# An early-fusion attention and expert block on one core: attention by pairs of sequences in place of single sequences

## The chip, the core and the metric

The kernel runs on one core of a Trainium2 chip. A core has five engines that run side by side, each with its own list of instructions: TensorE (PE in the rows; its weight loads are PEld), VectorE (DVE), ScalarE (ACT), GpSimd (POOL) and SyncE (SP, which here only issues DMAs). They meet through semaphores. TensorE writes to PSUM, which has eight banks of 128 partitions; everything else lies in SBUF.

The metric is the device time of one execution in microseconds. Times of profiled stretches are counted from the first instruction.

## What is computed

64 samples, each an image of 3x96x96 and a text of 32 rows of 256 values. The image becomes 36 patch rows, a class row is put ahead, and with the text each sample is a sequence of 69 rows. All that follows is float32.

```python
h = tokens(x)                                   # 64 x 37 x 256: patches times W_lin, bias, class row, positions
h = concatenate([h, txt], axis=1)               # 64 x 69 x 256
h = h + attention(layernorm(h))                 # 16 heads of 16, low-rank q and kv
h = h + ffn(layernorm(h))                       # 8 experts, the best 2 of each row

def attention(x):
    q = heads(layernorm(x @ W_dq) @ W_uq)
    k, v = heads(layernorm(x @ W_dkv) @ W_ukv)
    scores = q @ k.T / 4 * tril(ones)
    scores = where(scores == 0, -inf, scores)
    return (softmax(scores) @ v).reshape(...) @ W_o.T
```

## The kernel before

Five blocks follow one another, each closed by a barrier of all engines: `front` (patch embedding, first layer norm, down projections to `c_t`), `attention`, `output` (`W_o`, residual, second layer norm, gate logits), then routing, and the experts (76 tiles of 128 rows). The change is in `attention`, with a few loads moved in routing and a clearing moved out of `front`.

`attention` takes one sequence at a time. Its 69 query rows are cut in nine slots of 8 rows; a slot of all 16 heads is 128 score rows. Even heads (half o = 0) and odd heads (o = 1) have 64 rows each, and a slot needs 24, 48 or 69 keys (`KEYS`), so a sequence's scores are one tile of 128 x 423 (`WIDTH`). Query and key weights are multiplied together ahead of time (`absorbed`), so that scores are a product over 64 compressed values: `c_t` in array rows 64 to 127, and `c_swap`, a copy with its halves exchanged, in rows 0 to 63. The work of one sequence, by engine:

- TensorE: `project` (queries times `absorbed`, L681 and L683), `scores` (L662), `values` (keys times `w_v`, L692), `turn` (transposes of the probabilities, nine, in three groups, L702), `times_v` (L715).
- ScalarE: copies what TensorE made to SBUF (`g_sb` L605, `v_sb` L629, `p_t` L615, `o_t` L642 and L644) and takes the exponential (L637).
- VectorE: masks (L756, L768), takes sums and maxima per slot (L762, L777), inverts (L773), subtracts the maximum (L781).
- GpSimd: multiplies by the inverse sum (L586).

The code is written out as steps: in step s the engines work on different sequences, `project` on s, `scores` and `values` on s - 2, exponential and sums on s - 3, `turn` and `times_v` on s - 5. The order in a step is written by hand on each engine. A matmul in float32 leaves two records in the trace, a transpose one.

The two halves of `scores` are written so, one head half per half of the array's rows, into the same half of the partitions of one bank:

```python
for o in range(2):
    half = slice(o * PROJ, (o + 1) * PROJ)                                # PROJ = 64
    mm = pe.matmul(ps_s[par][half, col:col + KEYS[k]], g_sb[buf][half, par, j, :, :]..., keys_of(b, o, KEYS[k]))
```

While attention runs, SP loads the expert weights `W3` and the first half of `w12` (`W12[0]`), 512 KB an expert each; the second half (`W12[1]`) is loaded at the start of routing from ScalarE's queue.

Of the kernel before, what the change touches and what calls it, by code (L numbers as in the profile page):

```python
# [25 lines left out]
P = 128  # L26
# [3 lines left out]
HEAD_ROWS = 5  # L30
# [19 lines left out]
REACH = S + SLOTS * ROWS  # L50
CHUNK = 4
# [5 lines left out]
HK = HID // P  # L57
TILES = (TOKENS * TOP - E) // P + E
# [57 lines left out]
def until_gate(nc, sb, ps, sem, env):  # L116

    with ExitStack() as ctx:
# [13 lines left out]
        p_t = [sb(ctx, f"p_t{n}", [S, SLOTS * P]) for n in range(2)]  # L132
# [63 lines left out]
def front(nc, sb, ps, sem, env):  # L196
# [4 lines left out]
    absorbed, w_v, w_o_sb, minus_half, o_t, v_sb, p_t, zero_rows, consts_ready = (  # L201
        env[n] for n in ("absorbed", "w_v", "w_o_sb", "minus_half", "o_t", "v_sb", "p_t", "zero_rows", "consts_ready"))
# [12 lines left out]
    with ExitStack() as ctx:  # L215
# [94 lines left out]
        def _(pool):  # L310
# [192 lines left out]
def attention(nc, sb, ps, sem, env):  # L503
# [3 lines left out]
    absorbed, w_v, c_t, c_swap, keys_in, o_t, v_sb, p_t, ident = (  # L507
        env[n] for n in ("absorbed", "w_v", "c_t", "c_swap", "keys_in", "o_t", "v_sb", "p_t", "ident"))
    with ExitStack() as ctx:
        g_sb = [sb(ctx, f"g_sb{n}", [P, 2, SLOTS, PAIRS, ROWS]) for n in range(2)]  # L510
        blocked = sb(ctx, "blocked", [P, WIDTH])
        key_rank = sb(ctx, "key_rank", [P, WIDTH], env["i32"])
        lane_i = sb(ctx, "lane_i", [P, 2], env["i32"])
        lane = sb(ctx, "lane", [P, 3])
        masked = sb(ctx, "masked", [P, WIDTH])
        probs = [*(env["store"][:, n * WIDTH:(n + 1) * WIDTH] for n in range(3)), sb(ctx, "probs3", [P, WIDTH])]
        row_max = sb(ctx, "row_max", [P, SLOTS])
        row_sum = sb(ctx, "row_sum", [P, SLOTS])
        inv_sum = [sb(ctx, f"inv_sum{n}", [P, SLOTS]) for n in range(2)]
        ps_s = [ps(ctx, f"ps_s{n}", [P, 512]) for n in range(2)]  # L520
        ps_g = [ps(ctx, f"ps_g{n}", [P, 512])[:, 0:2 * REACH].rearrange("p (h t) -> p h t", h=2) for n in range(2)]
        ps_pt = [ps(ctx, f"ps_pt{n}", [P, 512]) for n in range(2)]
        ps_vo = ps(ctx, "ps_vo", [P, 2, 512])
        ps_v = ps_vo[0:S, :, 0:P]
        ps_o = ps_vo[:, 1, D:D + DK * SLOTS * ROWS].rearrange("p (u q) -> p u q", u=DK)

        ranks_made, lanes_made, blocked_made = sem("ranks_made"), sem("lanes_made"), sem("blocked_made")
        g_done, g_copied = sem("g_done"), sem("g_copied")
# [7 lines left out]
        ALL = BATCH + 6  # L536
        block = ctx.enter_context(nc.Block())

        def run(eng, body):
            for s in range(ALL):  # L540
                body(s, s % 4, lambda k: 0 <= s - k < BATCH)

        def by_slot(tile, k):

            return tile[:, OFFSETS[k]:OFFSETS[k] + 3 * KEYS[k]].rearrange("p (j c) -> p j c", j=3)

        @block.sync
        def _(sp):
# [4 lines left out]

            for c in range(3, BATCH // CHUNK):
                if c >= 4:

                    sp.wait_ge(scores_done, (c - 3) * CHUNK)
                    load_swapped(sp, env, c)
                if c < 3 + E:
                    e = c - 3  # L560
                    sp.dma_start(W3[:, e * HK * D:(e + 1) * HK * D].rearrange("p (c d) -> p c d", c=HK),
                                 env["w3"][e].rearrange("(c p) d -> p c d", p=P)).then_inc(early_in, 16)
                    sp.dma_start(env["W12"][0][:, e * 2 * HID:(e + 1) * 2 * HID],
                                 env["w12"][e, 0:P, :]).then_inc(early_in, 16)
            sp.wait_ge(early_in, 16 * E * 2)
# [3 lines left out]
        @block.gpsimd  # L569
        def _(pool):  # L570
            pool.iota(lane_i[:, 0:1], pattern=[[0, 1]], base=0, channel_multiplier=1).then_inc(ranks_made, 1)
            for k in range(3):

                pool.iota(by_slot(key_rank, k), pattern=[[-ROWS, 3], [1, KEYS[k]]], base=-3 * ROWS * k,
                          channel_multiplier=0).then_inc(ranks_made, 1)

            def body(s, quarter, active):
                par = quarter % 2
                if active(3):

                    b = s - 3
                    inverted = b + 1 if isinstance(b, int) else pool.to_reg(b + 1)
                    pool.wait_ge(inv_done, inverted)
                    x = probs[(quarter - 3) % 4]
                    for k in range(3):
                        last = pool.tensor_tensor(  # L586
                            by_slot(x, k), by_slot(x, k),
                            inv_sum[1 - par][:, 3 * k:3 * k + 3].unsqueeze(2).to_broadcast([P, 3, KEYS[k]]), ALU.mult)
                    last.then_inc(probs_ready, 1)

            run(pool, body)

        @block.scalar
        def _(act):
            def body(s, quarter, active):
                par = quarter % 2

                def copy_projected(k):
                    act.wait_ge(g_done, s + 1)
                    if k == 0 and par == 0:  # L600

                        after(act, scores_done, s - 2)
                    h = 4 * par + 2 * k
                    for a in range(2):
                        last = act.activation(  # L605
                            g_sb[quarter // 2][:, a, :, h:h + 2, :].rearrange("p j h q -> p h j q"),
                            ps_g[k][:, :, a * S:a * S + SLOTS * ROWS].rearrange("p h (j q) -> p h j q", q=ROWS), ACT.Copy)
                    last.then_inc(g_copied, 1)

                def copy_turned(k):  # L610
                    b = s - 5
                    act.wait_ge(pt_done, 3 * b + k + 1)
                    if k == 0:
                        after(act, o_done, b - 1)
                    act.activation(p_t[b % 2][0:KEYS[k], 3 * k * P:(3 * k + 3) * P],  # L615
                                   ps_pt[(b + k) % 2][0:KEYS[k], 0:3 * P], ACT.Copy).then_inc(pt_copied, 1)

                if active(5):
                    copy_turned(0)
                    copy_turned(1)  # L620
                if active(0):
                    copy_projected(0)
                    copy_projected(1)
                if active(2):
                    b = s - 2
                    act.wait_ge(v_done, b + 1)

                    after(act, o_done, b - 3)
                    act.activation(v_sb[b % 4][:, :, 0:4:3, :].rearrange("p (k g) i d -> p k g i d", k=2),  # L629
                                   ps_v.rearrange("p k (g i d) -> p k g i d", i=2, d=DH), ACT.Copy).then_inc(v_copied, 1)  # L630
                if active(5):
                    copy_turned(2)
                if active(3):
                    b = s - 3
                    act.wait_ge(shifted, b + 1)
                    x = probs[b % 4]
                    act.activation(x[:, :], x[:, :], ACT.Exp, scale=float(DH) ** -0.5).then_inc(exp_done, 1)  # L637
                if active(5):
                    b = s - 5
                    act.wait_ge(o_done, b + 1)  # L640
                    at = (2 * BODY_TILES + b // SPLIT) * P + b % SPLIT * HEAD_ROWS
                    act.activation(o_t[:, :, at:at + HEAD_ROWS], ps_o[:, :, 0:HEAD_ROWS], ACT.Copy)  # L642
                    by_kind = o_t[:, :, 0:2 * BODY_TILES * P].rearrange("p u (g b r) -> p u g b r", g=2, r=BODY)
                    act.activation(by_kind[:, :, :, b, :], ps_o[:, :, HEAD_ROWS:S].rearrange("p u (g r) -> p u g r", g=2),  # L644
                                   ACT.Copy).then_inc(o_copied, 1)
            run(act, body)

        @block.tensor
        def _(pe):
            def body(s, quarter, active):  # L650
                par = quarter % 2

                def scores():
                    b, buf = s - 2, (quarter - 2) % 4 // 2
                    pe.wait_ge(g_copied, s * 2 - 2 if b % 2 else s * 2)
                    after(pe, masked_done, b - 1)
# [10 lines left out]
                def keys_of(b, o, width):  # L667

                    if o:
                        return c_t[PROJ:P, b * S:b * S + width]  # L670
                    at = b % CHUNK * S
                    return c_swap[0:PROJ, b // CHUNK % 4, at:at + width]

                def project():
                    if s % CHUNK == 0:
# [716 lines left out]
```

## Time and profile before

| | us |
|---|---|
| median of 3 runs | 901.79 (901.31 to 904.79) |
| the profiled execution: its time | 898.2 |
| its span, first to last instruction | 896.4 |
| front, 0 to 94 | 94 |
| attention, 94 to 362 | 268 |
| output, 362 to 410 | 48 |
| routing, 410 to 464 | 54 |
| experts, 464 to the end | 432 |

| engine | busy us | share of the span |
|---|---|---|
| TensorE | 837.6 | 93% |
| ScalarE | 518.7 | 58% |
| VectorE | 463.9 | 52% |
| GpSimd | 416.1 | 46% |

The share of an engine is a mean over stages with different limits, so a stage has to be read by itself: what runs in one of its steps, and who waits for whom. A busy TensorE counts the time in which at least one matmul is under way, also while parts of the array stand empty.

### The profile page before, as it was taken

Reading aid. Unit: us, or ns where it says so; the run is one execution under the profiler, and the core shown is the slowest. Engines: PE = TensorE matmul, PEld = TensorE weight load, DVE = VectorE, ACT = ScalarE, POOL = GpSimd, SP = SyncE. Lnnn points to the kernel's source line nnn. Section 1 sums busy time; section 2 is a strip of 40 time slices with the busy share of each in tenths; the row PEclk is TensorE's granted clock in tenths of the full one; section 3 lists DMA queues with packets and bytes.
Section 4 is the critical chain, followed back from the end, with each engine's and each line's share of the span. In section 5 each row is a group of like instructions: output and inputs, shape, how many; then the busy total and the mean of one; then the engine's idle time right before and its main releaser. Section 6 shows DMA issues by size and latency. Waiting matters only on the chain.

```text
span 896.4 us, 27255 instructions
## 1 busy us (share of the span) xinstructions
PE 837.6 (93%) x9693; PEld 743.9 (83%) x9694; DVE 463.9 (52%) x1716; ACT 518.7 (58%) x1365; POOL 416.1 (46%) x561
## 2 busy tenths in 40 slices
PE   6999799999999998990979999999999999999994
PEld 5998688888788886750979999999999999999994
DVE  4665598988988887577632222222222222222221
ACT  2565577888888886462655555555555555555550
POOL 3343233323323233341025666666667666666653
PEclk9999799999999999895559999999999999999998
DMA  9440131231000000366012333332323333232332
GB/s 312 129 112 1 49 109 57 64 102 56 16 10 22 4 3 4 127 219 253 1 31 43 49 49 48 48 48 48 49 46 52 49 49 50 44 53 48 48 42 24
DMA packets 44092, 57.55 MB, mean 64 GB/s; under 512 B 7744, under 2 KB 37056, under 8 KB 44000
## 3 DMA queue, kind: packets, MB, share of 16 engines
q0 software_dynamic: 17024, 20.25, 14.6%
q1 hardware_dynamic: 23072, 29.50, 10.3%
q10 hardware_dynamic: 3904, 6.56, 2.1%
q8 instruction: 59, 0.97, 0.4%
q14 instruction: 33, 0.27, 0.1%
HBM read 34.60 MB, written 19.41 MB: 60 GB/s over the span
## 4 chain that ended last, share of the span: by engine, by line
PE 49%; DVE 2%; DMA 2%; issue 1%; POOL 0%; DVEq 0%; POOLq 0%
PE ps_h L1311 30%; PE ps_y L1320 14%; PE ps_h L1288 3%; PE ps_xt_moe L1301 2%; DMA out<-y_sb,dest 1%; DMA x_in<-normed_rows,source_i 0%; POOL out L1073 0%; PE ps_h L1279 0%; DVE running L1125 0%; POOL prob_in L1059 0%; DVE at_row L1158 0%; PE ps_h L1280 0%; DVE work L1139 0%; DVE work L1102 0%; DVE first L1104 0%
## 5 line engine op out<-in xcount | busy, mean ns | idle before, releaser
L1311 PE MATMUL ps_h<-x_t,w_tile 128*128 128x128 f32 x2432 | 285.0, 276 | 0.0
L1311 PEld LDWEIGHTS ps_h<-x_t,w_tile 128*128 128x128 f32 x2432 | 278.7, 193 | 0.1
L1205 DVE TENSOR_TENSOR hidden_t<-gated,ps_h 128x512 f32<-128x512 f32 x76 | 52.2, 687 | 248.2 <-PE ps_h L1311 248.2
L1253 ACT ACTIVATE w_tile<-W 128x1024 f32 x152 | 152.4, 1049 | 24.8 <-issue 24.7
L1320 PE MATMUL ps_y<-W,hidden_t 128*128 x608 | 143.7, 379 | 0.0
L1073 POOL DMA_INDIRECT out<-y_sb,dest x76 | 123.3, 1623 | 31.7 <-issue 28.3
L1247 ACT ACTIVATE x_t<-ps_xt_moe 128x256 f32<-128x256 f32 x76 | 29.2, 384 | 177.0 <-PE ps_xt_moe L1301 177.0
L586 POOL TENSOR_TENSOR store<-store,inv_sum 128x72 f32<-128x72 f32 x144 | 57.9, 430 | 141.4 <-DVE inv_sum L773 141.4
L1059 POOL DMA_INDIRECT prob_in<-prob_rows,prob_at x76 | 77.1, 1014 | 92.1 <-DVE weight L1214 81.7
L1320 PEld LDWEIGHTS ps_y<-W,hidden_t 128*128 128x128 f32 x608 | 109.8, 190 | 11.8
L1029 POOL DMA_INDIRECT x_in<-normed_rows,source x74 | 78.8, 1064 | 25.8 <-issue 22.1
L615 ACT ACTIVATE p_t<-ps_pt 24x384 f32<-24x384 f32 (+2 forms) x192 | 86.6, 481 | 4.6 <-PE ps_pt L702 1.4
L662 PE MATMUL ps_s<-c_swap,g_sb 64*64 64x24 f32 (+2 forms) x1152 | 82.4, 221 | 0.0
L662 PE MATMUL ps_s<-c_t,g_sb 64*64 64x24 f32 (+2 forms) x1152 | 82.4, 221 | 0.0
L662 PEld LDWEIGHTS ps_s<-c_swap,g_sb 64*64 64x64 f32 x1152 | 73.1, 136 | 11.0 <-ACT g_sb L605 9.9
L662 PEld LDWEIGHTS ps_s<-c_t,g_sb 64*64 64x64 f32 x1152 | 73.1, 136 | 0.0
L702 PE MATMUL ps_pt<-ident,store 128*69 128x128 f32 (+2 forms) x432 | 65.9, 280 | 2.4 <-POOL store L586 1.3
L605 ACT ACTIVATE g_sb<-ps_g 128x144 f32<-128x144 f32 x256 | 53.6, 295 | 17.0 <-PE ps_g L683 17.0
L702 PEld LDWEIGHTS ps_pt<-ident,store 128*69 128x69 f32 (+2 forms) x432 | 39.3, 112 | 17.8 <-issue 7.4
L1218 DVE TENSOR_SCALAR y_sb<-ps_y,weight 128x256 f32<-128x256 f32 x76 | 36.8, 484 | 33.4 <-PE ps_y L1320 19.7
L756 DVE SCALAR_TENSOR_TENSOR masked<-ps_s,blocked 128x423 f32<-128x423 f32 x64 | 38.2, 597 | 29.3 <-PE ps_s L662 29.3
L497 PE MATMUL ps_emb<-W,W 128*128 128x256 f32 x228 | 52.8, 382 | 0.0
(169 smaller groups left out, 1412.5 us busy)
## 6 DMA issues: line engine op xcount, KB each, us to landing
W<-w SPq DMA_DIRECT2D x16, 512.0 KB, 4.8
W<-patches SPq DMA_DIRECT2D x19, 384.0 KB, 6.2
out<-store SPq DMA_DIRECT2D x35, 128.0 KB, 1.8
normed_rows<-store SPq DMA_DIRECT2D x35, 128.0 KB, 1.7
W<-w ACTq DMA_DIRECT2D x8, 512.0 KB, 7.4
c_swap<-c_t SPq DMA_DIRECT2D x32, 69.8 KB, 2.1
rows<-txt ACTq DMA_DIRECT2D x3, 512.0 KB, 17.8
prob_in<-prob_rows,prob_at POOLq DMA_INDIRECT x76, 2.4
```

What stands on the lines that cost most here:

```text
L497: mm = pe.matmul(ps_emb[m % 2], patch_sb[m % LOADS][:, k, :], w_lin_sb[:, k, :], start=(k == 0), stop=(k == FK - 1))
L586: last = pool.tensor_tensor(by_slot(x, k), by_slot(x, k), inv_sum[1 - par][:, 3 * k:3 * k + 3].unsqueeze(2).to_broadcast([P, 3, KEYS[k]]), ...
L605: last = act.activation(g_sb[quarter // 2][:, a, :, h:h + 2, :].rearrange("p j h q -> p h j q"), ps_g[k][:, :, a * S:a * S + SLOTS * ROWS] ...
L615: act.activation(p_t[b % 2][0:KEYS[k], 3 * k * P:(3 * k + 3) * P], ps_pt[(b + k) % 2][0:KEYS[k], 0:3 * P], ACT.Copy).then_inc(pt_copied, 1)
L662: mm = pe.matmul(ps_s[par][half, col:col + KEYS[k]], g_sb[buf][half, par, j, :, :].rearrange("p h q -> p (h q)"), keys_of(b, o, KEYS[k]), ...
L702: mm = pe.transpose(ps_pt[(b + k) % 2][0:KEYS[k], j * P:(j + 1) * P], probs[b % 4][:, at:at + KEYS[k]], ident[:, :])
L1029: pool.indirect_dma_start(out=x_in[par][:, :], out_offset=None, in_=normed_rows[:, :], in_offset=bass.IndirectOffsetOnAxis(ap=index, axis= ...
L1059: pool.indirect_dma_start(out=prob_in[par][:, :], out_offset=None, in_=prob_rows[:, :], in_offset=bass.IndirectOffsetOnAxis(ap=prob_at[par ...
L1073: pool.indirect_dma_start(out=out[:, :], out_offset=bass.IndirectOffsetOnAxis(ap=dest[par][:, 0:1], axis=0), in_=y_sb[par][:, :], in_offse ...
L1253: last = act.activation(w_tile[par][:, k, :], W12[k][:, bass.ds(expert * (2 * HID), 2 * HID)], ACT.Copy)
L1311: mm = pe.matmul(ps_h[1 - par][:, half, c * P:(c + 1) * P], w_tile[1 - par][:, k, half * HID + c * P:half * HID + (c + 1) * P], x_t[1 - pa ...
L1320: mm = pe.matmul(ps_y[par][:, 0:D], hidden_t[par][:, c, :], W3[:, bass.ds(down_expert * (HK * D) + c * D, D)], start=(c == 0), stop=(c == ...
```

## The change

A step of `attention` takes two sequences, i = 0 and 1; there are 32 such pairs and 36 steps in place of 64 sequences and 70 steps. `scores` puts sequence i into columns 64 i to 64 i + 63 of the array (and so into these partitions) and head half o into bank o. All four quarters of the array have a matmul in a slot. The score tile is 128 x 2 x 423, partition by sequence and head, and mask, sums, maxima, subtraction, exponential and the multiplication run over both halves in one instruction. Transposes are 18 a pair in six groups, two of three in each of two PSUM banks by turns (`ring`), with `times_v`'s sums using the same two banks. `values` shares its banks with `project`. The stages are one step closer: `scores` one step behind `project`, exponential and sums two, `turn` and `values` three, `times_v` four.

`p_t` doubles in size and lies at the end of `W12[0]`. Five of its eight loads therefore move to the start of routing, and all thirteen `W12` loads of routing are issued by SP, ahead of the store of `prob_rows`. The clearing of `p_t` moves from `front` to the start of `attention`, on GpSimd. `c_swap` is reloaded after `values` in place of `scores`.

```diff
-        ps_s = [ps(ctx, f"ps_s{n}", [P, 512]) for n in range(2)]
-        ps_pt = [ps(ctx, f"ps_pt{n}", [P, 512]) for n in range(2)]
+        ps_s = [ps(ctx, f"ps_s{n}", [P, 2, 512]) for n in range(2)]
+        ps_gv = ps(ctx, "ps_gv", [P, 2, 512])
+        ring = [ps(ctx, f"ring{n}", [P, 512]) for n in range(2)]
...
-            for n in range(2):
-                pool.memset(p_t[n][:, :], 0.0).then_inc(consts_ready, 1)
...
+            for n in range(2):
+                pool.memset(p_t[n], 0.0).then_inc(pt_cleared, 1)
...
                 def scores():
...
-                        for o in range(2):
+                        for i, o in ((0, 0), (1, 1), (1, 0), (0, 1)):
                             half = slice(o * PROJ, (o + 1) * PROJ)
-                            mm = pe.matmul(ps_s[par][half, col:col + KEYS[k]],
-                                           g_sb[buf][half, par, j, :, :].rearrange("p h q -> p (h q)"),
-                                           keys_of(b, o, KEYS[k]), start=True, stop=True)
+                            mm = pe.matmul(ps_s[m % 2][i * PROJ:(i + 1) * PROJ, o, col:col + KEYS[k]],
+                                           g_sb[m % 2][half, i, j, :, :].rearrange("p h q -> p (h q)"),
+                                           keys_of(2 * m + i, o, KEYS[k]), start=True, stop=True)
...
+                def turn(r):
+                    m, (o, k) = s - 3, GROUPS[r]
+                    if r == 0:
+                        pe.wait_ge(probs_ready, m + 1)
+                        after(pe, pt_copied, 6 * m - 1)
+                    elif r == 2:
+                        after(pe, o_copied, m)
+                    else:
+                        pe.wait_ge(pt_copied, 6 * m + max(r - 1, 1))
...
-                    dve.scalar_tensor_tensor(masked[:, :], ps_s[par][:, 0:WIDTH], 0.0, blocked[:, :], ALU.is_equal,
-                                             ALU.max).then_inc(zero_marked, 1)
+                    dve.scalar_tensor_tensor(masked[:, :, :], ps_s[m % 2][:, :, 0:WIDTH], 0.0, blocked_twice, ALU.is_equal,
+                                             ALU.max).then_inc(zero_marked, 1)
...
+            for e in range(E):
+                for k in range(DK):
+                    if k or e >= EARLY:
+                        sp.dma_start(W12[k][:, e * 2 * HID:(e + 1) * 2 * HID],
+                                     env["w12"][e, k * P:(k + 1) * P, :]).then_inc(weights_in, 16)
             sp.wait_ge(probs_known, 1)
...
-            for k in range(1, DK):
-                for e in range(E):
-                    act.dma_start(W12[k][:, e * 2 * HID:(e + 1) * 2 * HID],
-                                  env["w12"][e, k * P:(k + 1) * P, :]).then_inc(weights_in, 16)
```

TensorE before, from the `times_v` of one step over `turn`, `project` and `values` to the last `turn`; the 18 matmuls of `scores` follow (ps_vo holds values and sums, ps_pt the transposes):

```order
L715 MATMUL ps_vo<-p_t,v_sb 32x72 [waits o_copied,pt_copied,v_copied]
L715 MATMUL ps_vo<-p_t,v_sb 32x72 x15
L702 MATMUL ps_pt<-ident,store 24x128 [waits pt_copied,probs_ready]
L702 MATMUL ps_pt<-ident,store 24x128 x2
L702 MATMUL ps_pt<-ident,store 48x128 [waits pt_copied]
L702 MATMUL ps_pt<-ident,store 48x128 x2
```

TensorE now, from `times_v` of a pair to the last `turn` of the next; `project`, the 36 matmuls of `scores`, one `turn` and `project` again come ahead of the next `times_v` (`W_0` is `p_t`, `ring` the two shared banks):

```order
L750 MATMUL ring<-W_0,v_sb 32x72 [waits pt_copied,v_copied]
L750 MATMUL ring<-W_0,v_sb 32x72 x31
L727 MATMUL ring<-ident,store 48x128 [waits pt_copied]
L727 MATMUL ring<-ident,store 48x128 x2
L737 MATMUL ps_gv<-w_v,c_swap 69x128 [waits v_copied,g_copied]
L737 MATMUL ps_gv<-w_v,c_t 69x128
L737 MATMUL ps_gv<-w_v,c_swap 69x128
L737 MATMUL ps_gv<-w_v,c_t 69x128
L727 MATMUL ring<-ident,store 69x128 [waits o_copied]
L727 MATMUL ring<-ident,store 69x128 x2
L727 MATMUL ring<-ident,store 24x128 [waits pt_copied]
L727 MATMUL ring<-ident,store 24x128 x2
```

After `times_v` there are now five groups of three transposes in a row, four of them behind `values`; each waits for a copy of ScalarE, where three groups a sequence were spread between `project`, `values` and `scores`.

ScalarE before, one step (store and probs are the probabilities):

```order
L615 ACTIVATE p_t<-ps_pt 24x384 [waits o_done,pt_done]
L615 ACTIVATE p_t<-ps_pt 48x384 [waits pt_done]
L605 ACTIVATE g_sb<-ps_g 128x2x9x8 [waits g_done]
L605 ACTIVATE g_sb<-ps_g 128x2x9x8
L605 ACTIVATE g_sb<-ps_g 128x2x9x8 [waits g_done]
L605 ACTIVATE g_sb<-ps_g 128x2x9x8
L629 ACTIVATE v_sb<-ps_vo 69x8x2x16 [waits o_done,v_done]
L615 ACTIVATE p_t<-ps_pt 69x384 [waits pt_done]
L637 ACTIVATE probs<-probs 128x423 [waits shifted]
L642 ACTIVATE o_t<-ps_vo 128x2x5 [waits o_done]
L644 ACTIVATE o_t<-ps_vo 128x2x2x32
```

ScalarE now, the part of a step behind `times_v`, up to the copies of the next step's first `project`:

```order
L651 ACTIVATE o_t<-ring 128x2x2x5 [waits o_done]
L659 ACTIVATE o_t<-ring 128x2x2x32 x2
L632 ACTIVATE W_0<-ring 48x384 [waits pt_done]
L668 ACTIVATE v_sb<-ps_gv 69x8x2x16 [waits o_done,v_done]
L668 ACTIVATE v_sb<-ps_gv 69x8x2x16
L632 ACTIVATE W_0<-ring 69x384 [waits pt_done]
L632 ACTIVATE W_0<-ring 24x384 [waits pt_done]
L632 ACTIVATE W_0<-ring 48x384 [waits pt_done]
L632 ACTIVATE W_0<-ring 69x384 [waits pt_done]
L618 ACTIVATE g_sb<-ps_gv 128x2x9x8 [waits scores_done,g_done]
L618 ACTIVATE g_sb<-ps_gv 128x2x9x8 x3
```

The copies of the sums stand ahead of five copies of transposes, and the copies of values between the first and the second of these.

## Rows read from the trace of the kernel before

**Rows 1.** Steady attention: stretch, length, busy PE, PEld, DVE, ACT, POOL (instructions), PEclk, DMA, GB/s.
```profile
112.00:349.00 237.00, 237.00 (x5306) 191.29 (x5303) 212.03 (x719) 190.88 (x652) 71.78 (x179) 1.00 0.14 42
```

**Rows 2.** TensorE, one steady step in order of time: start, length, line, operation, count.
```profile
200.49 0.83 PE L702 MATMUL ps_pt<-ident,probs 128*24 128x128 f32 x6
201.25 0.38 PE L681 MATMUL ps_g<-c_t,absorbed 64*128 64x141 f32 x1
201.83 0.27 PE L692 MATMUL ps_vo<-w_v,c_swap 64*69 64x128 f32 x1
202.15 0.55 PE L702 MATMUL ps_pt<-ident,probs 128*69 128x128 f32 x3
202.62 0.23 PE L662 MATMUL ps_s<-c_swap,g_sb 64*64 64x24 f32 x1
202.63 0.23 PE L662 MATMUL ps_s<-c_t,g_sb 64*64 64x24 f32 x1
203.83 0.71 PE L715 MATMUL ps_vo<-p_t,v_sb 69*32 69x72 f32 x32
```

**Rows 3.** TensorE, the times_v before it, cut at 199.93 and at 200.05.
```profile
199.85 0.27 PE L715 MATMUL ps_vo<-p_t,v_sb 69*32 69x72 f32 x4
199.85 0.40 PE L715 MATMUL ps_vo<-p_t,v_sb 69*32 69x72 f32 x12
```

**Rows 4.** ScalarE in the same step, in order of time, with its idle time.
```profile
200.63 0.18 ACT L642 ACTIVATE o_t<-ps_vo 128x10 f32<-128x10 f32 x1 [0.47 <-PE ps_vo L715]
200.70 0.27 ACT L644 ACTIVATE o_t<-ps_vo 128x128 f32<-128x128 f32 x1
201.03 0.85 ACT L615 ACTIVATE p_t<-ps_pt 24x384 f32<-24x384 f32 x2
202.05 0.84 ACT L605 ACTIVATE g_sb<-ps_g 128x144 f32<-128x144 f32 x4 [0.17 <-PE ps_g L683]
202.75 0.39 ACT L629 ACTIVATE v_sb<-ps_vo 69x256 f32<-69x256 f32 x1
203.01 0.51 ACT L615 ACTIVATE p_t<-ps_pt 69x384 f32<-69x384 f32 x1
203.59 0.56 ACT L637 ACTIVATE store<-store 128x423 f32<-128x423 f32 x1
```

**Rows 5.** VectorE and GpSimd: groups by shape (112 to 349), then the same step.
```profile
L762 DVE TENSOR_REDUCE row_sum<-store 128x3 f32<-128x207 f32 x45 | 16.2, 360 | 0.0
L781 DVE TENSOR_TENSOR store<-store,row_max 128x144 f32<-128x144 f32 x45 | 28.7, 638 | 0.0
...
201.90 1.21 POOL L586 TENSOR_TENSOR store<-store,inv_sum 128x72 f32<-128x72 f32 x3 [2.77 <-DVE inv_sum L773]
203.95 0.60 DVE L756 SCALAR_TENSOR_TENSOR masked<-ps_s,blocked 128x423 f32<-128x423 f32 x1 [0.40 <-PE ps_s L662]
```

**Rows 6.** Attention's first scores, its last transposes and last times_v, and output's first matmul.
```profile
100.41 0.30 PE L662 MATMUL ps_s<-c_swap,g_sb 64*64 64x24 f32 x1
...
349.81 0.22 PE L662 MATMUL ps_s<-c_swap,g_sb 64*64 64x69 f32 x1
...
357.23 2.30 PE L702 MATMUL ps_pt<-ident,probs 128*24 128x128 f32 x9
360.15 1.19 PE L715 MATMUL ps_vo<-p_t,v_sb 69*32 69x72 f32 x32 [0.62 <-issue]
362.05 0.78 PE L879 MATMUL ps_wo<-w_o_sb,o_t 128*128 128x264 f32 x1 [0.71 <-PEq L509]
```

**Rows 7.** Weight loads: rate in 40 slices of 405 to 470, and first use of weights.
```profile
GB/s 236 238 99 149 239 391 401 416 424 411 295 10 0 0 0 0 0 0 0 0 10 0 0 0 0 0 0 0 0 5 0 0 88 0 76 86 0 81 13 83
...
455.73 2.00 ACT L1253 ACTIVATE w_tile<-W 128x1024 f32 x2
```

**Rows 8.** The start of front: GpSimd's clearing of p_t, VectorE's first operation.
```profile
1.75 4.19 DVE L386 TENSOR_SCALAR center<-ident 128x128 f32<-128x128 f32 x1 [1.62 <-POOL ident L315]
...
3.81 2.05 POOL L324 MEMSET p_t<- 69x1152 f32 x2
```

More of the change, by code:

```diff
@@ L506, in attention @@
     ALU, ACT, AX = env["ALU"], env["ACT"], env["AX"]
-    absorbed, w_v, c_t, c_swap, keys_in, o_t, v_sb, p_t, ident = (
-        env[n] for n in ("absorbed", "w_v", "c_t", "c_swap", "keys_in", "o_t", "v_sb", "p_t", "ident"))
+    absorbed, w_v, c_t, c_swap, keys_in, o_t, v_sb, ident = (
+        env[n] for n in ("absorbed", "w_v", "c_t", "c_swap", "keys_in", "o_t", "v_sb", "ident"))
+    GROUPS = [(o, k) for o in range(2) for k in range(3)]
     with ExitStack() as ctx:
@@ L589, in body @@
                     last.then_inc(probs_ready, 1)
-            run(pool, body)
+            run(body)
         @block.scalar
         def _(act):
[L595 to L607, printed above, removed]
-                    last.then_inc(g_copied, 1)
[L610 to L620, printed above, removed]
@@ L633, in body @@
-                if active(3):
[L634 to L645, printed above, removed]
@@ L648, in _, with keys_of, body, project @@
+            run(body)
         @block.tensor
         def _(pe):
-            def body(s, quarter, active):
-                par = quarter % 2
+            def keys_of(b, o, width):
+                if o:
+                    return c_t[PROJ:P, b * S:b * S + width]
+                at = b % CHUNK * S
+                return c_swap[0:PROJ, b // CHUNK % 4, at:at + width]
+            def body(s, active):
+                def project(half):
+                    b = 2 * s
+                    if half == 0:
+                        if b % CHUNK == 0:
+                            pe.wait_ge(keys_in[b // CHUNK % 4], 32 * (b // (4 * CHUNK) + 1))
+                        after(pe, v_copied, s - 3)
+                    after(pe, g_copied, 2 * s + half)
+                    at = b % CHUNK * S
+                    for h in range(2):
+                        pe.matmul(ps_g[0][:, h, :], absorbed[0:PROJ, 2 * half + h, :], c_t[0:PROJ, b * S:b * S + REACH],
+                                  start=True, stop=True)
+                        mm = pe.matmul(ps_g[1][:, h, :], absorbed[PROJ:P, 2 * half + h, :],
+                                       c_swap[PROJ:P, b // CHUNK % 4, at:at + REACH], start=True, stop=True)
+                    mm.then_inc(g_done, 1)
@@ L721, in body, with values @@
-                if active(5):
-                    turn(0)
+                def values():
+                    m = s - 3
+                    pe.wait_ge(g_copied, min(2 * s + 2, 2 * NP))
+                    after(pe, v_copied, m)
+                    for i in range(2):
+                        for k in range(2):
+                            mm = pe.matmul(ps_v[:, i, k, :], keys_of(2 * m + i, k, S), w_v[k * PROJ:(k + 1) * PROJ, :],
+                                           start=True, stop=True)
+                    mm.then_inc(v_done, 1)
@@ L730, in body @@
-                if active(2):
-                    scores()
-                if active(5):
-                    times_v()
-            run(pe, body)
+                    for r in range(2, 6):
+                        turn(r)
+            run(body)
         @block.vector
```

267 lines of the change are left out of this document (148 added, 119 removed).

## The prediction

> **What bounds the kernel now.** First the busy time of steady attention [rows 1]: TensorE is busy for all of its 237 us, VectorE 212, ScalarE 191, GpSimd 72, and the granted clock is 1.00. So attention is bound by TensorE, but as a chain of groups, not at its peak; the next two engines have 10% and 20% of slack. Then one step in order of time [rows 2, 3]: `times_v` starts at 199.85 and again at 203.83, so a sequence takes 3.98 us, a pair 7.96. Starts give the groups: `times_v` 0.64 (to 200.49), six transposes 0.76, `project` 0.58, `values` 0.32, three transposes 0.47, `scores` 1.21. Nothing waits in between but some 0.1 to 0.2 us where the form of the matmuls changes, and that is inside these numbers. Last the other engines: ScalarE stands idle 0.47 us ahead of `o_t` and 0.17 ahead of `g_sb` [rows 4], VectorE 0.40 us a step, for `scores` [rows 5]. Only what shortens TensorE's step shortens the stage, until ScalarE or VectorE takes over.
>
> **The change part by part.** *Scores.* A sequence has 18 matmuls, 36 records, two by two: the one from `c_swap` (array rows 0 to 63) at 202.62, that from `c_t` (rows 64 to 127) at 202.63 [rows 2]. So 18 rounds of two take 1.21 us, 0.067 us a round, and half of the array is empty. A pair now has 72 records, four to a round if the quarters run side by side. The nearest row for different columns of the same array rows is `times_v`: 4 records by 199.93, 12 by 200.05 with 0.13 us between the ends of the 4th and the 12th, so four column groups start together each 0.065 us, each with weights of its own [rows 3]. Rounds of four at 0.065 to 0.067 us make 18 x 0.067 = 1.21 us for a pair. The other bound is no overlap of columns: 36 rounds of two, 2.42 us as now. I take 1.21: `times_v` shows the columns overlapping and `scores` the rows; nothing shows both at once.
>
> A rule speaks against it. The Trainium skill ("TensorE: Matmul & The Clock Gate", section "Part 3: Packing small matmuls — row/col tiling") says that a weight load overlaps a matmul in flight only where the two stand in different row groups. In `times_v` all four column groups share their rows, and rounds of four come each 0.065 us, so here the trace disagrees; by the rule `scores` would stay at 2.42, which is the first rival.
>
> *The rest of TensorE's step.* Work is the same, in fewer groups [rows 2]: `project` twice 0.58 = 1.16; `times_v` 16 rounds, 2 x 0.64 - 0.12 for one change of form = 1.15; `values` 0.55 (twice 0.32, less what neighbouring groups hide, plus a change of form); 18 transposes at 0.76 / 6 = 0.127, so 0.38 a group: `turn(0)` 0.45 and `turn(1)` 0.42 with a change, `turn(2)` 0.47, three more 1.14. Sum with `scores`: 1.16 + 1.21 + 0.45 + 1.15 + 0.42 + 0.55 + 0.47 + 1.14 = 6.55 us a pair, against 7.96.
>
> *The added waits.* After `times_v` two banks serve five groups of transposes, and each needs a copy by ScalarE first. I walk it from the end of `times_v` (0.00). ScalarE starts 0.14 us after TensorE's group ends (200.49 to 200.63) [rows 2, 4]. The sums: three copies, 0.07 + 0.16 + 0.2, done by 0.64. `turn(1)` is done at 0.56, its copy (0.85 / 2 = 0.43 us) runs 0.60 to 1.03. `values` is done at 1.11; two copies of 0.26 each (202.75 to 203.01), to 1.63. Copy of `turn(2)` (0.51), to 2.14, of `turn(3)` to 2.55. TensorE: `turn(2)` 0.97 to 1.45, `turn(3)` to 1.83; `turn(4)` must wait for the copy of `turn(2)` and some 0.1 us of signalling (VectorE starts 0.12 us after TensorE's group, 203.83 to 203.95 [rows 2, 5]): 2.24 to 2.62; `turn(5)` for that of `turn(3)`: 2.65 to 3.03. So TensorE waits 0.43 us, and behind `turn(4)` are queued `turn(5)` and the whole next step. From there `project`, `scores`, `turn(0)`, `project`, `times_v` take 0.62 + 1.21 + 0.45 + 0.58 + 1.15 = 4.01. In that time ScalarE has the two last copies (to 3.7), `g_sb` (0.70, from 3.8), the exponential (0.56 + 423 columns at 1 ns, about 0.95), a copy, `g_sb` again (to 6.9), in time for `times_v` at 7.05. **T = 7.05 us a pair**. Bounds: 6.55, without any wait, and 8.25, with `scores` at 2.42.
>
> *ScalarE and VectorE.* ScalarE's starts in the step of today sum to 0.40 + 0.85 + 0.70 + 0.26 + 0.51 + 0.56 = 3.28; a pair 6.56, less an exponential's fixed part and one copy of sums, about 6.2: under 7.05, with little to spare. VectorE has 3.98 - 0.40 = 3.58 a step. Longer instructions save their fixed parts: 207 columns cost 0.36, 423 cost 0.60 [rows 5], 1.1 ns a column, so five passes of 423 columns more are 2.3 us, 5.9 in all. The subtraction of 144 columns takes 0.638 where a sum of as many would take 0.29, while GpSimd multiplies beside it (201.90 to 203.11); GpSimd's pass grows to about 2.0 us, and I add up to 0.4: 5.9 to 6.3. Both stay below T. Softmax on both at once is thus worth nothing by itself; it keeps VectorE off the path.
>
> *Start and end.* First `scores`: 100.41 now [rows 6], about 99.9 with no `values` ahead of it. The start-up runs at a lower pace of work and, as now, a lower clock; I give nothing for it. From the last scores to output's first matmul it is 362.05 - 349.81 = 12.2 us. With a pair in flight: VectorE +2.5, exponential +0.4, sums +0.3, GpSimd +0.8, three groups of transposes more at (360.15 - 357.23) / 3 = 0.97 each, +2.9, `times_v` +1.2, copies +0.2: 20.5.
>
> *Loads and clearing.* Routing now loads 13 x 512 KB = 6.8 MB. The eight of today run at about 410 GB/s and are over some 13 us after 410; 6.8 MB take 17 us, to about 428, and `w_tile` first reads them at 455.73 [rows 7]: hidden with 27 us to spare; without that cover it would cost its 17 us. SP's store of `prob_rows`, queued behind, is due at 456. ScalarE's issues go, but it waits there for VectorE. Clearing `p_t`, now twice as large, takes 2 x 2.1 us of GpSimd at attention's start (two of 1.05 in `front` [rows 8]) and can hold VectorE's mask set-up to about 100, as it holds VectorE's first operation for 4.19 us in `front`; scores are first read at about 101.5: nothing. In `front` up to 2 us are freed, but the patches' base arrives later than that: 0, at most -1.
>
> *Sum.* Output starts at 99.9 + 31 x 7.05 + 1.2 + 20.5 = 340.2, against 362.05: -22 us. The profiled execution's 898.2 becomes 876; the median of the runs shown is 901.79, 3.6 above it, and I predict from that: **about 880**. Each 0.1 us of T is 3.1 us.
>
> **The rivals.** *A, columns don't overlap (slower).* One row half takes its columns in turn; `scores` costs 2.42. The saved group overhead is then less than the new wait for the ring: T = 8.25, last scores +1.2, output at 378.6: +17, 918. It decides from T = 7.75, that is `scores` at 1.9. For it: no row shows two columns of 64 sharing array rows. Against it: rows 3.
>
> *B, another chain takes the step.* ScalarE's 6.2 us hang on TensorE at four places a step (sums, `values`, two of `project`), VectorE's pass and the exponential on each other. With 0.15 us more at three of them T = 7.5: -8, 894.
>
> *C, the wait at the ring vanishes.* Copies come a little closer, T = 6.6: -36, 866.
>
> *D, TensorE's clock.* It is 1.00 where TensorE never pauses [rows 1]; now it would pause 0.5 us in 7. If part of attention ran at the lower of its two levels, 0.87 on the mean, TensorE's 6.55 would be 7.5 and T near 8.0: +7, 909.
>
> **How the numbers follow.** A difference under 0.5%, 4.5 us, can hardly be told from none here. My forecast (T from 6.8 to 7.35; 872 to 889) has 0.57, C 0.10, B 0.14, A 0.13, D 0.06. The range holds forecast and B, and most of C: 862 to 900, about 0.8, with A and D outside. Faster by over 0.5% (T under 7.6): forecast, C and nearly all of B, 0.79. Within 0.5%: the rest of B and half of D, 0.07. Slower: A and what is left, 0.14.
>
> **What would show it.** In the changed profile: four records of `scores` each 0.06 to 0.07 us and a pair's `scores` in 1.2 to 1.3 us (A wrong) or 2.4 (A right); `times_v` every 7.0 to 7.1 us; an idle TensorE of 0.3 to 0.5 us a step, put down to ScalarE's copies of transposes (C wrong); VectorE idle 0.7 us a step for `scores`; granted clock 1.00 in the steady part (D wrong); no wait for weights behind 455 - 22 = 433; routing and experts as long as before. I am wrong if VectorE or ScalarE is found without idle time, or if `scores` is slower than 1.9 us a pair.

## The result, and the profile after

The changed kernel takes **877.56 us** (median of 4 runs, 877.07 to 878.85), the kernel before 901.67 (4 runs beside it): a ratio of **0.973, interval 0.970 to 0.975**, 24 us less. The profiled execution took 877.28 us, its span 875.6 (before 898.2 and 896.4). From front to back, in spans: front and attention's first loads came 1.6 us later (attention starts at 95.8 here, at 94.2 before, and at 94.3 to 97.0 in the seven kernels below, all with the same front, so that is scatter), attention is 20.4 us shorter, output and what lies between it and routing 2.2 us shorter, the rest as long as before.

The steady part of attention, in the columns of [rows 1]:

```profile
118.00:310.00 192.00, 182.49 (x4664) 137.56 (x4665) 162.19 (x320) 161.25 (x529) 54.46 (x81) 1.00 0.14 38
```

TensorE was busy all the time in [rows 1], and now stands idle for 5% of it, at full clock. VectorE's share fell from 89% to 84%, ScalarE's rose from 81% to 84%. What TensorE does in one step, in order of time (start, length, line, operation, count, idle time before it), to be held against [rows 2]:

```profile
206.23 0.87 PE L727 MATMUL ring<-ident,store 128*69 128x128 f32 x6
207.42 0.91 PE L727 MATMUL ring<-ident,store 128*48 128x128 f32 x6 [0.31 <-ACT W L632]
208.25 0.38 PE L696 MATMUL ps_gv<-c_t,absorbed 64*128 64x141 f32 x1
...
208.93 0.23 PE L711 MATMUL ps_s<-c_swap,g_sb 64*64 64x24 f32 x1
208.94 0.23 PE L711 MATMUL ps_s<-c_t,g_sb 64*64 64x24 f32 x1
208.95 0.23 PE L711 MATMUL ps_s<-c_swap,g_sb 64*64 64x24 f32 x1
208.95 0.23 PE L711 MATMUL ps_s<-c_t,g_sb 64*64 64x24 f32 x1
209.01 0.21 PE L711 MATMUL ps_s<-c_swap,g_sb 64*64 64x24 f32 x1
...
210.15 0.50 PE L727 MATMUL ring<-ident,store 128*24 128x128 f32 x3
210.58 0.38 PE L696 MATMUL ps_gv<-c_t,absorbed 64*128 64x141 f32 x1
...
211.26 1.21 PE L750 MATMUL ring<-W,v_sb 69*32 69x72 f32 x64
212.40 0.51 PE L727 MATMUL ring<-ident,store 128*48 128x128 f32 x3
212.84 0.32 PE L737 MATMUL ps_gv<-w_v,c_swap 64*69 64x128 f32 x1
...
213.43 0.77 PE L727 MATMUL ring<-ident,store 128*69 128x128 f32 x5
```

Two things are to be seen. Four records of `scores` begin within 0.02 us, the next four 0.08 later, and all 72 take from 208.93 to 210.15, 1.22 us for a pair; in [rows 2] it was 1.21 for one sequence. And ahead of `turn(4)`, at 207.42, TensorE waits 0.31 us for ScalarE's copy. A step is 7.21 us (25 of the 31 intervals from one pair's first mask on VectorE to the next pair's), in place of 7.96 a pair.

ScalarE and VectorE in the same step, to be held against [rows 4, 5]:

```profile
207.96 0.88 ACT L632 ACTIVATE W<-ring 48x384 f32<-48x384 f32 x2 [0.24 <-PE ring L727]
209.05 0.84 ACT L618 ACTIVATE g_sb<-ps_gv 128x144 f32<-128x144 f32 x4 [0.20 <-PE ps_gv L698]
209.75 0.93 ACT L640 ACTIVATE probs<-probs 128x846 f32<-128x846 f32 x1
...
212.54 0.25 ACT L656 ACTIVATE o_t<-ring 128x10 f32<-128x10 f32 x2 [0.32 <-PE ring L750]
...
210.29 1.04 DVE L793 SCALAR_TENSOR_TENSOR masked<-ps_s,blocked 128x846 f32<-128x846 f32 x1 [1.57 <-PE ps_s L711]
```

Neither is without idle time. The waits of attention (120 to 310 us; who waited for whom, us in total, times, longest) say the same in sums:

```profile
DVE masked L793 <- PE ps_s L711: 28.9, 26, 1.9
PEld ring L727 <- ACT W L632: 15.8, 26, 0.6
...
PE ring L727 <- ACT W L632: 8.4, 26, 0.3
```

VectorE waits 28.9 / 26 = 1.1 us a step for `scores`, and TensorE 0.3 us once a step, ahead of `turn(4)`. The end of attention and the first work of output, to be held against [rows 6]:

```profile
324.68 0.22 PE L711 MATMUL ps_s<-c_swap,g_sb 64*64 64x69 f32 x1
...
339.64 0.90 PE L727 MATMUL ring<-ident,store 128*48 128x128 f32 x6 [0.32 <-ACT W L632]
...
343.31 7.36 PE L914 MATMUL ps_wo<-w_o_sb,o_t 128*128 128x264 f32 x32 [0.89 <-PEq L508]
```

### The profile page after: what moved, and what is told of

Its sections match the earlier page's. It is cut to its first block, busy times and chain, and to the rows that moved or that the text cites. A ratio compares the mean times of both kernels' runs of the same rounds, so it can differ in the third digit from the quotient of the medians.

```text
span 875.6 us, 26478 instructions
## 1 busy us (share of the span) xinstructions
PE 806.5 (92%) x9693; PEld 706.8 (81%) x9694; DVE 433.1 (49%) x1332; ACT 508.5 (58%) x1302; POOL 404.7 (46%) x465
## 4 chain that ended last, share of the span: by engine, by line
PE 50%; DVE 2%; DMA 2%; issue 1%; POOL 0%; DVEq 0%; POOLq 0%
PE ps_h L1347 30%; PE ps_y L1356 14%; PE ps_h L1324 3%; PE ps_xt_moe L1337 2%; DMA out<-y_sb,dest 1%; DMA x_in<-normed_rows,source_i 0%; POOL out L1113 0%; PE ps_h L1315 0%; DVE running L1165 0%; POOL prob_in L1099 0%; DVE at_row L1198 0%; PE ps_h L1316 0%; DVE work L1141 0%; DVE first L1144 0%; DVE work L1179 0%
## 5 line engine op out<-in xcount | busy, mean ns | idle before, releaser
L601 POOL TENSOR_TENSOR store<-store,inv_sum 128x144 f32<-128x144 f32 (+2 forms) x66 | 44.2, 698 | 118.7 <-DVE inv_sum L810 118.7
L632 ACT ACTIVATE W<-ring 24x384 f32<-24x384 f32 (+2 forms) x192 | 85.8, 481 | 8.6 <-PE ring L727 8.2
L727 PE MATMUL ring<-ident,store 128*24 128x128 f32 (+2 forms) x396 | 61.5, 282 | 9.3 <-ACT W L632 8.5
L618 ACT ACTIVATE g_sb<-ps_gv 128x144 f32<-128x144 f32 x256 | 53.6, 296 | 23.1 <-PE ps_gv L698 23.1
L727 PEld LDWEIGHTS ring<-ident,store 128*24 128x24 f32 (+2 forms) x396 | 33.7, 112 | 27.7 <-ACT W L632 14.9
L696 PE MATMUL ps_gv<-c_t,absorbed 64*128 64x141 f32 x256 | 51.5, 325 | 4.6 <-ACT g_sb L618 3.8
L698 PE MATMUL ps_gv<-c_swap,absorbed 64*128 64x141 f32 x256 | 51.5, 325 | 0.0
L696 PEld LDWEIGHTS ps_gv<-c_t,absorbed 64*128 64x128 f32 x256 | 37.3, 200 | 17.3 <-issue 13.3
L793 DVE SCALAR_TENSOR_TENSOR masked<-ps_s,blocked 128x846 f32<-128x846 f32 x32 | 33.3, 1039 | 35.8 <-PE ps_s L711 35.8
L332 POOL TENSOR_TENSOR rstd<-spread_z,minus_half 128x2 f32<-128x2 f32 x35 | 24.2, 690 | 53.6 <-DVE spread_z L409 53.6
```

The lines of the kernel that those rows point to most:

```text
L618: last = act.activation(g_sb[s % 2][:, a, :, h:h + 2, :].rearrange("p j h q -> p h j q"), ps_g[k][:, :, a * S:a * S + SLOTS * ROWS].rearra ...
L632: act.activation(p_t[m % 2][0:KEYS[k], at:at + 3 * P], turned_bank(s, r)[0:KEYS[k], 0:3 * P], ACT.Copy).then_inc(pt_copied, 1)
L696: pe.matmul(ps_g[0][:, h, :], absorbed[0:PROJ, 2 * half + h, :], c_t[0:PROJ, b * S:b * S + REACH], start=True, stop=True)
L727: mm = pe.transpose(turned_bank(s, r)[0:KEYS[k], j * P:(j + 1) * P], probs[m % 3][:, o, at:at + KEYS[k]], ident[:, :])
```

## The experiments

All were compared with the kernel before; the changed kernel's 877.56 stands beside them.

### Scores without the array's quarters

```diff
-    mm = pe.matmul(ps_s[m % 2][i * PROJ:(i + 1) * PROJ, o, col:col + KEYS[k]],
+    mm = pe.matmul(ps_s[m % 2][half, i, col:col + KEYS[k]],
...
-                   turned[:, o, :, i, 4 * u + g, :],
+                   turned[:, i, :, o, 4 * u + g, :],
```

> Theory P (the gain is the packing of scores into four quarters): with pairs, softmax over both and the new order all kept, but head half o back in columns o and the sequence in the bank, two matmuls run side by side in place of four. Scores of a pair go from 1.22 to 2.4 us, the step from 7.21 to 8.4, the kernel to about 877.6 + 31 x 1.2 + 1 = 916 us, slower than the kernel before pairs. Rival S (the gain is fewer, longer steps and the softmax on both at once; TensorE's packing hides behind other waits): 876 to 882.

910.53 us, ratio 1.008 (1.006 to 1.010). TensorE's first scores of a step, and what follows them:

```profile
199.79 0.23 PE L711 MATMUL ps_s<-c_swap,g_sb 64*64 64x24 f32 x1
199.80 0.23 PE L711 MATMUL ps_s<-c_t,g_sb 64*64 64x24 f32 x1
199.87 0.21 PE L711 MATMUL ps_s<-c_swap,g_sb 64*64 64x24 f32 x1
...
202.06 0.50 PE L727 MATMUL ring<-ident,store 128*24 128x128 f32 x3
```

Now two start together and the next 0.08 us later; `scores` take 202.06 - 199.79 = 2.27 us, and a step 8.26. The wait ahead of `turn(4)` is still 0.33 us, so the rest of the step did not move. The four quarters are worth 1.05 us a step and 33 us in all. With everything else of the change kept, the kernel is 0.8% slower than before. That is close to the first rival's price (a step of 8.25 us, and 918), and it confirms that this term decided the sign.

### Rows in turn

```diff
-    for i, o in ((0, 0), (1, 1), (1, 0), (0, 1)):
+    for i, o in ((0, 0), (1, 0), (0, 1), (1, 1)):
```

> The four matmuls of a slot in another order: both columns of array rows 0 to 63 first, then both of rows 64 to 127, so that neighbours share their rows. Theory P (each quarter takes its work by itself): scores 1.2 us, 876 to 880. Rival R (a weight load overlaps only where the row half differs from the matmul in flight, and the order of the changed kernel is what lets it): scores 1.8 to 2.4 us, 895 to 915.

878.61 us, ratio 0.973 (0.971 to 0.975), a step of 7.21: no difference. The scores of a step, and what follows them:

```profile
209.48 0.24 PE L711 MATMUL ps_s<-c_swap,g_sb 64*64 64x24 f32 x2
209.49 0.24 PE L711 MATMUL ps_s<-c_t,g_sb 64*64 64x24 f32 x2
...
210.70 0.50 PE L727 MATMUL ring<-ident,store 128*24 128x128 f32 x3
```

They take 210.70 - 209.48 = 1.22 us, as in the changed kernel. The order of the quarters is free, also with two neighbours in the code that share array rows.

### Softmax cut in halves again

```diff
-    dve.scalar_tensor_tensor(masked[:, :, :], ps_s[m % 2][:, :, 0:WIDTH], ...)
+    for o in range(2):
+        dve.scalar_tensor_tensor(masked[:, o, :], ps_s[m % 2][:, o, 0:WIDTH], ...)
```

and likewise for the second mask, the sums, the maxima and the subtraction.

> VectorE takes each operation of the softmax in two instructions, one per head half, as many as two sequences had before; all else as in the changed kernel. Theory P: VectorE's 6.13 us of a step become about 7.1, just under the step of 7.21; 878 to 887, so that softmax on both at once is worth 0 to 9 us here. Rival S (the softmax on both at once is the gain): 890 to 902.

880.40 us, ratio 0.976 (0.973 to 0.978). The steady part, in the columns of [rows 1]:

```profile
118.00:310.00 192.00, 183.00 (x4684) 138.07 (x4686) 178.40 (x613) 161.78 (x530) 51.23 (x81) 1.00 0.14 38
```

VectorE is 178.40 us busy in place of 162.19, 0.6 us more a step (1 us had been expected), and the usual step is still 7.21: it only uses up idle time. Softmax on both at once shows 3 us here, which can't be told from none: the two intervals overlap.

### The values copied later

```diff
-    copy_turned(1)
+    for r in range(1, 4):
+        copy_turned(r)
     ...                                  # copies of values
-    for r in range(2, 6):
+    for r in range(4, 6):
```

> ScalarE copies the values behind the copies of the transposes 2 and 3 in place of ahead of them. Theory P: TensorE's wait of 0.3 to 0.6 us for those copies ahead of turn(4) goes, the step falls from 7.21 to 6.75 to 6.9 us, the kernel to 863 to 868. Rival L (ScalarE is at its limit, so the wait only moves to the copies that now come later): 875 to 879.

881.15 us, ratio 0.975 (0.973 to 0.978), outside both ranges. The wait did not go, and the usual step stayed at 7.20 to 7.25 us. ScalarE and TensorE around it:

```profile
204.83 0.85 ACT L632 ACTIVATE W<-ring 69x384 f32<-69x384 f32 x2 [0.58 <-PE ring L728]
...
204.25 0.87 PE L728 MATMUL ring<-ident,probs 128*69 128x128 f32 x6
205.37 0.91 PE L728 MATMUL ring<-ident,probs 128*48 128x128 f32 x6 [0.25 <-ACT W L632]
```

Now ScalarE itself stands idle 0.58 us until `turn(2)` is done and copies at once, and still TensorE waits 0.25 us for the copy. So the copy of the values, standing ahead in ScalarE's queue, was at most 0.06 us of the 0.31. What is left is the round trip of the two banks: `turn(2)` ends at 204.69 (204.25 and half of 0.87), its copy starts 0.14 later and takes some 0.43, the signal back 0.1, which makes 205.36; `turn(3)` ends at 205.12 and has nothing behind it until then. By this reckoning no order on ScalarE takes away a wait inside four turns in a row; the next experiment moves two of the four elsewhere. The 3.6 us above the changed kernel are not in the usual step: the profiled execution, the longest of the four (883.86 us), has one step of 10.05 us. In it TensorE stops for 1.18 us in the middle of `times_v`, and the granted clock, 1.00 before, is 0.86 from 190 to 202 us. Such pauses come up again below.

### Turns spread over the step

```diff
 TensorE:  if active(0): project(0)
+          if active(4):
+              for r in range(4, 6): turn(r, s - 1)
           if active(1): scores()
           ...
-              for r in range(2, 6): turn(r)
+              for r in range(2, 4): turn(r)
 ScalarE:  if active(0): copy_projected(0)
+          if active(4): copy_turned(4, s - 1)
           ...                            # exponential
+          if active(4): copy_turned(5, s - 1)
```

> The last two turns of each pair are done one step later, behind the next step's first projection and ahead of its scores, and ScalarE's copies of them go with them (the first ahead of the exponential, the second behind it); nothing is computed otherwise. Theory R: the wait of 0.31 us a step that is left on TensorE is the round trip of the ring of two banks (a turn, its copy by ScalarE, and the turn after next), which binds only where four turns stand in a row. With two of the four moved, every bank is wanted again only 0.9 us or more after its copy was due, so the wait goes: a step of 6.9 us in place of 7.21, TensorE idle under 0.1 a step, and 867 to 870 us (31 steps by 0.31 us are 9.6 us off 877.6). Theory S: the step is paced by ScalarE, with 6.2 us of copies and the exponential in each step and some of them always waiting for another engine; the wait then only moves to another place (the scores or times_v would wait for copies), the step stays at 7.15 to 7.25 us and the time at 875 to 880. In either case the last pair's drain may be up to 1 us longer, since its last two turns come a step later.

**871.53 us, ratio 0.966 (0.964 to 0.969)**, better than the changed kernel, whose interval it does not touch. The steady part:

```profile
118.00:310.00 192.00, 190.12 (x4955) 147.09 (x4958) 168.64 (x332) 164.62 (x555) 55.98 (x83) 1.00 0.13 38
```

TensorE is busy 99% of the time, and its waits for ScalarE's copies are gone. A usual step is 6.76 to 6.85 us. That bears out the ring theory; against ScalarE as the pace speaks that it now does the same work in a shorter step (164.62 / 192 = 86% busy). The gain is 0.4 us a usual step, 12 us in all, but only 6 arrive, which puts the time 1.5 us above the range of the ring theory. The drain from the last mask to output's first matmul grew from 18.3 to 20.9 us (I had allowed 1 us). In the changed kernel the clock stays at 1.00 all through the drain; here TensorE stands idle for 1.4 us before 322.2 us, and then, in the columns of [rows 1]:

```profile
322.00:326.00 4.00, 3.68 (x78) 2.75 (x79) 1.25 (x4) 2.13 (x8) 1.89 (x3) 0.67 0.02 4
```

From 326 to 330 us the clock is 0.90, and then 1.00 again. How much of the longer drain this is was not isolated. And seven steps are longer by 0.2 to 0.9 us (3.8 us together), where TensorE's idle time is put to nothing that the trace names. The changed kernel has two such steps, of 7.97 and 7.70 us.

### The expert weights loaded late, and early

Six of the seven long steps start between 125 and 206 us. There SP loads expert weights, one or two loads of 512 KB every 14 us, so the loads were moved. In both kernels here the turns are spread.

```diff
 late:   for c in range(3, BATCH // CHUNK):
             ...                          # loads of swapped keys only
+        for e in range(E): ...           # all eleven loads of W3 and W12
 early:
+        for e in range(E): ...           # the same, ahead
         for c in range(3, BATCH // CHUNK):
             ...
```

> The kernel with spread turns, with all eleven early loads of the experts' weights moved behind the last load of swapped keys, to about 275 us. In the kernel with spread turns, seven of 28 steady steps are 0.2 to 0.9 us longer than the usual 6.79 us (3.8 us together), five of them between 125 and 205 us, where these loads are issued one after the other, and TensorE's idle time there is put to nothing that the trace names; the traces show instruction loads on DMA queues of their own in the same stretch. Theory L: TensorE's next instructions arrive late where a weight load of 0.5 MB is ahead of them on the DMA engines. Then the steps up to 270 us are all 6.75 to 6.85 us, longer ones appear only behind the moved loads, and the time is 0 to 3 us under 871.5 (868 to 872). Theory N: the long steps have nothing to do with the loads; they stay at the same places (steps 5, 8, 13 to 16 and 26, by 0.2 to 0.9 us), and the time stays at 870 to 873.

> The kernel with spread turns, with all eleven early loads of the experts' weights issued at the start of attention (95 us), ahead of the loads of swapped keys; 5.5 MB at some 410 GB/s are over by about 110 us, while the pipeline still fills. Theory L (instructions late behind the loads): no step beyond the fill is longer than 6.85 us, a stall of up to 1 us may stand in the fill, and the time is 867 to 870 us, 2 to 4 under 871.5. Theory N: long steps at the same places as with the loads spread out, and 870 to 873 us.

Late: 873.68 us, ratio 0.968 (0.966 to 0.971), above both ranges. From 135 to 264 us every step is 6.76 to 6.86 us, then one is 7.06. The loads run from 275 to 293 us, and from 271 on the steps are 6.97, 7.77 and 11.14 us. TensorE in the last two of these:

```profile
282.63 0.27 PE L730 MATMUL ring<-ident,store 128*24 128x128 f32 x1 [0.86 <-issue]
...
286.62 0.69 PE L753 MATMUL ring<-W,v_sb 69*32 69x72 f32 x28
289.87 0.82 PE L753 MATMUL ring<-W,v_sb 69*32 69x72 f32 x36 [2.56 <-issue]
```

And the DMA queues from 274 to 302 us (packets, MB, share of 16 engines):

```profile
q1 hardware_dynamic: 4960, 6.04, 64.8%
q8 instruction: 4, 0.07, 0.9%
```

TensorE stops in the middle of one `times_v`, after 28 of 64 records, for 2.56 us; no wait stands there in the code. The step of 11.14 us is 4.3 us too long, and the pause is not all of it. The granted clock, 1.00 up to 290 us, fell behind the pause (columns of [rows 1]):

```profile
290.00:294.00 4.00, 4.00 (x59) 2.92 (x56) 1.77 (x3) 2.54 (x8) 0.95 (x1) 0.69 0.90 283
294.00:298.00 4.00, 4.00 (x110) 3.02 (x111) 1.22 (x3) 2.96 (x9) 0.00 (x0) 0.88 0.13 45
```

The place is right, the price was not: loads in a bunch lengthened these steps by more than spread ones did, and the kernel is no faster than 871.53.

Early: **869.52 us, ratio 0.964 (0.961 to 0.966)**, the lowest time here. Beyond the fill one step of 7.32 us is left of the long ones:

```profile
118.00:310.00 192.00, 191.43 (x5005) 148.43 (x5004) 171.36 (x337) 167.18 (x563) 57.07 (x85) 1.00 0.06 13
```

The long steps mostly went where the loads went, in one trace of each kernel. Why is not shown by an experiment, but the traces say something of it. The queue q8, named "instruction", brings packets of 16 KB, one about every 5 us, and only TensorE has instructions enough for them (9,329 records from 118 to 310 us in the changed kernel, ScalarE 529). Beyond the fill, from 125 to 310 us, in all nine kernels, TensorE pauses seven times for more than 0.4 us, and each pause ends 1.26 to 1.45 us after such a packet has come in. Six of them begin beside a weight load or within 2 us behind it. The seventh, 0.42 us at 274.6 us with spread turns, has no load near. So it is likely that TensorE's own instructions come late, and that the loads are one cause of it, but not the only one. The step of 7.32 us stays open, as do five of 7.06 to 7.16 us in these two kernels.

Between 871.53 and 869.52 the intervals overlap, so the times alone don't show the gain of 2 us. In the traces the way from the first mask to the last is 208.5 us in place of 212.4, 1.3 of it in the fill, but the drain takes 1.1 us longer.

## Why the prediction was right

**Scores** were forecast at 1.21 us a pair and took 1.22. The evidence was indirect, columns from [rows 3] and rows from [rows 2]; both at once behave as each alone. One rule weighed against it: the Trainium skill ("TensorE: Matmul & The Clock Gate", "Part 3: Packing small matmuls — row/col tiling") says that a weight load overlaps a matmul in flight only where the two stand in different row groups. The runs do not agree: with two quarters side by side in place of four, the same matmuls took 1.05 us a step more, and putting those of the same rows next to each other cost nothing (877.56 and 878.61 us). Rival A falls.

**The wait at the ring** was forecast at 0.43 us ahead of `turn(4)` and is 0.31, at that place and put to ScalarE's copies. Rival C (it vanishes) falls. The walk had the right mechanism: two banks, a copy ahead of each second turn. The copy of the values in it was hardly a part of the cause, as its move showed (0.25 us were left). Spreading the turns took the wait away and 0.4 us off the step.

**The step** was forecast at 7.05 us and is 7.21. From start to start the groups are: `turn(2)` and `turn(3)` 0.88, the wait 0.31, `turn(4)` and `turn(5)` 0.83, `project` twice 0.68, `scores` 1.22, `turn(0)` 0.43, `times_v` 1.14, `turn(1)` 0.44, `values` 0.59. The largest difference is `project`, 1.36 in place of 1.16; the four turns in a row took 0.1 more than summed, and the shorter wait gives 0.12 back. Of `project`, 0.58 us in [rows 2] (201.25 to 201.83) is followed by `values`, whose tiles also take 64 rows and more than 64 columns of the array; now `scores` (64 columns) or `times_v` (69 rows, 32 columns) follows, and it takes 0.68. The 0.1 us fits what the prediction read where the form of the matmuls changes, but was not tested by itself. The sum took the length of a group from a place with other neighbours.

**ScalarE and VectorE** were forecast at 6.2 and 5.9 to 6.3 us a pair. 161.25 / 192 and 162.19 / 192 of 7.21 us are 6.06 and 6.09. GpSimd's pass was forecast at 2.0 us and takes 2.02. Rival B falls: no other chain is at its limit, cutting VectorE's operations in halves again left the step where it was, and with spread turns the same work of ScalarE fits into a step of 6.8 us.

**The clock** is 1.00 in the steady part with a pause of 0.31 us in each step, so rival D falls. It did fall behind longer pauses, of 1.18 and 2.56 us, in two of the experiments. In the fill it was otherwise. These are four stretches of the changed kernel, from its fill and its drain, then two of the kernel before, in the columns of [rows 1]:

```profile
106.00:110.00 4.00, 3.89 (x84) 3.52 (x86) 2.75 (x8) 1.75 (x5) 0.00 (x0) 0.50 0.02 6
110.00:114.00 4.00, 3.06 (x52) 2.46 (x54) 3.97 (x10) 1.68 (x8) 0.96 (x2) 0.50 0.00 0
...
338.00:342.00 4.00, 3.01 (x70) 2.19 (x72) 0.00 (x0) 2.71 (x8) 0.00 (x0) 1.00 0.00 0
342.00:346.00 4.00, 3.11 (x40) 2.61 (x29) 1.49 (x5) 0.53 (x3) 2.38 (x15) 1.00 0.07 22
```

```profile
106.00:110.00 4.00, 2.88 (x58) 2.31 (x56) 3.85 (x14) 1.90 (x8) 1.20 (x3) 1.00 0.02 6
...
362.00:366.00 4.00, 3.95 (x9) 3.15 (x10) 0.92 (x3) 0.00 (x0) 2.39 (x15) 0.50 0.09 33
```

In the fill the clock stayed at the lower of its two levels until 114 us, where it had risen by 106 before; I had given that nothing. From the first scores to the first mask it took 103.97 - 101.59 = 2.4 us, where I had put 1.2 for these scores. The drain went the other way. It was forecast at 20.5 us from the last scores to output and is 343.31 - 324.68 = 18.6: its three more groups of transposes had been priced at 0.97 us each from [rows 6], a stretch with the clock at 0.50 to 0.89 and 0.62 us of idle time in it, and they now ran at 1.00, at 0.45 us each.

**Output** was taken as unchanged and gained 2.2 us. Its first 10 records took 4.74 us at clock 0.50 before, and 32 took 7.36 now. From output's first matmul to the first use of expert weights it was 455.73 - 362.05 = 93.7 us [rows 6, 7], and is 434.74 - 343.31 = 91.4. From there to the end nothing changed (440.7 and 440.9 us).

**Loads and clearing** were forecast at nothing, and cost nothing. The rate in 40 slices of 383 to 448 us, the first use of weights, and attention's start on GpSimd and VectorE, to be held against [rows 7, 8]:

```profile
GB/s 239 185 221 97 147 376 386 411 431 408 411 413 413 413 406 58 0 0 0 5 0 0 0 0 0 0 0 0 10 0 0 0 93 0 0 96 66 40 43 81
...
434.74 2.00 ACT L1289 ACTIVATE w_tile<-W 128x1024 f32 x2 [0.40 <-issue]
...
96.56 3.98 POOL L593 MEMSET W<- 69x2304 f32 x2
...
97.29 3.48 DVE L785 TENSOR_SCALAR blocked<-key_rank,lane 128x423 f32<-128x423 int32 x1
```

The 13 loads are over by about 409 us, 25 us ahead of their first use. VectorE's set-up is held beside GpSimd's clearing until 100.8, and the first mask starts at 103.97.

In sum, output was forecast to start at 340.2 us and started at 343.31: first scores 1.7 us later (nearly all of it front), the first pair 1.2 more, the steps 221.0 in place of 218.6, the drain 2.2 less counted from the last mask. Output gave 2 us back. The span fell by 20.8, not 22; the 3.6 us by which I set the median above the profiled execution did not recur (877.56 and 877.28), so that 880 was 2.4 too high. That the total came so near is in part luck: 5.3 us too little at the start and in the steps stand against 4.4 us too much in the drain and output.

## What to carry to other kernels

Matmuls of 64 rows and 64 columns can run four abreast, in quarters of the array: look for two neighbouring rows in the trace that show rows side by side and columns side by side, and price it from them. A ring of two banks has a round trip (a group, the start of the copy, the copy, the signal); put other work of TensorE between the groups that use it instead of reordering the copying engine. Take the length of a group from a place with like neighbours and a like clock. Bulk loads are worth moving to where TensorE is not the bound, though here that gave 2 us at most.

## What was not expected

- Bulk loads lengthen steps of an engine that reads nothing of them: TensorE stood for 2.56 us in the middle of `times_v` beside a bunch of 5.8 MB, steps grew by up to 0.9 us beside one or two loads of 512 KB, and next to none was left with the loads in the fill. A pause costs a second time where the clock falls behind it: the step with the 2.56 us was 4.3 us too long.
- TensorE's clock stayed at 1.00 through a drain in which TensorE was busy 3.01 of 4 us, and stood at 0.50 through a stretch of the fill in which it was busy 3.89 of 4 us. At the start of output a clock of 1.00 in place of 0.50 goes with 2.2 us less.
- VectorE's set-up of 423 columns took 3.48 us beside GpSimd's clearing, and 0.44 us in the kernel before, where GpSimd was idle then:

```profile
95.69 0.44 DVE L748 TENSOR_SCALAR blocked<-key_rank,lane 128x423 f32<-128x423 int32 x1
```

In `front`, without the clearing, the operation of [rows 8] took 2.19 us in place of 4.19. These three operations ended within 0.3 us behind GpSimd's clearings at that place (in attention at 100.77 and 100.54). Neither was on the path.
